# Dense edge counts made per edge tile, with 12 destinations and one product, in place of 80 buckets of 32 nodes

### Which function is being tuned?

```python
def _rgcn_layer(x, W, self_w, b, src, dst, edge_type, num_nodes):
    xW = jnp.einsum('ni,rio->rno', x, W)          # 8 relations, 256 x 256
    msg = xW[edge_type, src]
    agg = jax.ops.segment_sum(msg, dst, num_segments=num_nodes)
    return agg + x @ self_w + b
...
def _gcn_layer(h_in, W, b, src, dst, norm, deg_inv, n):
    h = h_in @ W
    msg = h[src] * norm[:, None]                  # norm from the degrees
    agg = jax.ops.segment_sum(msg, dst, num_segments=n)
    return agg + h * deg_inv[:, None] + b
...
x = x + _L0_gnn_ref(_layernorm(x), ..., edge_index, edge_type_8)   # two _rgcn_layer
x = x + _L0_ffn_ref(...)                                           # 8 experts, top 2
x = x + _L1_gnn_ref(_layernorm(x), edge_index, ...)                # three _gcn_layer
x = x + _L1_ffn_ref(...)                                           # 8 experts, top 2
```

### What was edited?

The counts are made per edge tile instead of per bucket. The destinations of one edge tile are taken relative to the tile's first node and are 12 wide, so the one-hot of (destination, source tile) pairs has 240 columns; one product per edge tile fills one bank, and VectorE adds it into one of three fp16 strips in SBUF, laid out by destination and then source tile, with a spill of 12 destinations that is merged into the next strip. 196 edge tiles are counted in the first layer and 125 in the second, spread over all 313 steps. ScalarE's copies of the banks are gone; the strips are cleared by DMA (19 clears of 128 x 1400 fp32) and the counts are zeroed once by GpSimd. The relation one-hots and their sums are 8 x 12 wide instead of 8 x 16, the pieces of zeros that clear the sums are 280 columns instead of 384, and the first layer makes 12 strips instead of 11. The convolutions and the degree products read the strips with a stride of 20 elements.

```diff
-NARROW = 32
-NARROWS = NPAD // NARROW
-PER = P // NARROW
-WINDOW = 6
-KEYS = TILES * NARROW
-KEYSTEP = 4096
-COUNTWORK = WINDOW * P + NPAD
...
-WIN = 16
+WIN = 12
 KEYROW = P + WIN
+SLOTW = REL * WIN
 SUMW = KD * REL * KEYROW
 SUMS = 3
 STEP = P * NODES // EDGES
 DRIFT = 32
-ZEROS = SUMW // KD // 3
-STRIPS_FIRST = 11
+PAIRS = WIN * TILES
+PAIRHOTS = 4
+COUNTROW = KEYROW * TILES
+COUNTS = 3
+SRCS = 6
+COUNTWORK = SRCS * P + COUNTS * COUNTROW // 2
+ZEROS = SUMW // KD // 4
+CLEARS = COUNTROW // 2 // ZEROS
+STRIPS_FIRST = 12
+COUNTED = 2
+TAKEN = 4
 SPACING = 7
-COUNTED = 5
-TAKEN = 10
...
@@ edge_layout @@
...
+                nc.gpsimd.memset(self.counts, 0.0)
...
+                step(v.scalar_tensor_tensor(out=count_offset, in0=third, scalar=-float(COUNTS * KEYROW), in1=count_offset, op0=ALU.mult, op1=ALU.add))
+                v.tensor_single_scalar(count_offset, count_offset, float(TILES), ALU.mult)
...
-                v.tensor_reduce(nmin, by_tile(narrowf), AX.X, ALU.min)
-                step(v.tensor_reduce(nmax, by_tile(narrowf), AX.X, ALU.max))
-                for c in range(ECH):
-                    v.tensor_scalar(narrows[c], self.iota[:, 0:NARROWS], nmin[:, c:c + 1], None, ALU.is_ge)
-                    last = v.tensor_scalar(narrows[ECH + c], self.iota[:, 0:NARROWS], nmax[:, c:c + 1], None, ALU.is_gt)
-                last.then_inc(compared, 1)
...
@@ relational_layer @@
...
+        counted = range(0, closed(STRIPS_FIRST - 1) + 1) if first else range(opened(STRIPS_FIRST), ETILES)
+        strips_closed = [b for b in range(TILES - 1) if closed(b) in counted] + [TILES - 1] * (not first)
...
+        def count_step(i):
+            return i * ETILES // len(counted)
...
+            return next((i for i in range(len(counted)) if count_step(i) == t - after), None)
+        def strip_cells(b, at, n):
+            begin = (b % COUNTS * KEYROW + at) * TILES
+            return counts[:, begin:begin + n * TILES]
...
+        def last_of(b):
+            return (closed(b) if b + 1 < TILES else ETILES - 1) - counted[0]
...
+        strips_cleared = [b for b in strips_closed if first or b + COUNTS < TILES]
...
+        def strip_done(eng, b):
+            if b + 1 < TILES:
+                eng.wait_ge(strip_merged, nth_strip(b) + 1)
+            else:
+                eng.wait_ge(count_added, len(counted))
...
-                    sp.wait_ge(bank_out, 2 * PER * (n + 1))
-                    sp.dma_start(self.tab_counts[b], strips[n % 2]).then_inc(strip_stored[n % 2], 16)
+                    strip_done(sp, b)
+                    sp.dma_start(self.tab_counts[b], strip_cells(b, 0, P)).then_inc(strip_stored[n % 2], 16)
+                def clear_strip(b):
+                    sp.wait_ge(strip_merged, nth_strip(b) + 1 if b in strips_closed else len(strips_closed))
+                    if b in strips_here:
+                        n = b - strips_here[0]
+                        sp.wait_ge(strip_stored[n % 2], 16 * (n // 2 + 1))
+                        sp.wait_ge(misc_full, nth["degree", b] + 1)
+                    begin = b % COUNTS * COUNTROW // 2
+                    to = self.counts[:, begin:begin + COUNTROW // 2].rearrange("p (a c) -> p a c", c=ZEROS)
+                    of = self.zero.rearrange("p (a c) -> p a c", a=1).broadcast_to([P, CLEARS, ZEROS])
+                    sp.dma_start(to, of).then_inc(counts_cleared[b % COUNTS], 16)
...
-                    to = self.onehots[:, h * GROUP * P:h * GROUP * P + len(tiles) * P]
+                    to = self.onehots[:, h * GROUP * SLOTW:(h * GROUP + len(tiles)) * SLOTW]
                     for j, t in enumerate(tiles):
-                        last = nc.scalar.activation(to[:, j * P:(j + 1) * P], self.iota[:, 0:P], ACT.Square, scale=-1.0, bias=self.rel[:, t:t + 1])
+                        last = nc.scalar.activation(to[:, j * SLOTW:(j + 1) * SLOTW], self.iota[:, 0:SLOTW], ACT.Square, scale=-1.0,
+                                                    bias=self.rel[:, t:t + 1])
...
-                def take_counts(i):
-                    b, q = buckets[i] // PER - strips_here[0], buckets[i] % PER
-                    act.wait_ge(count_full, (i + 1) * WINDOW)
-                    if q == 0 and b >= 2:
-                        act.wait_ge(strip_stored[b % 2], 16 * (b // 2))
-                    for g in range(2):
-                        to = strips[b % 2][:, g * (NPAD // 2):(g + 1) * (NPAD // 2)].rearrange("p (g c) -> p g c", c=P)
-                        nc.scalar.activation(to[:, :, q * NARROW:(q + 1) * NARROW], psC[g][:, 0:half].rearrange("p (g c) -> p g c", c=NARROW),
-                                             ACT.Copy).then_inc(bank_out, 1)
...
-                    v.tensor_tensor(to, to, psS[t % len(psS)][:, 0:KD * P].rearrange("p (s w) -> p s w", w=WIN), ALU.add).then_inc(added, 1)
+                    v.tensor_tensor(to, to, psS[t % len(psS)][:, 0:KD * SLOTW].rearrange("p (s w) -> p s w", w=WIN), ALU.add).then_inc(added, 1)
...
-                def count_hots(i, at, j):
+                def count_places_of(j):
+                    tiles = counted[j * GROUP:(j + 1) * GROUP]
+                    _, values = nc.values_load_multi_w_load_instructions(
+                        self.count_at[0:1, tiles[0]:tiles[-1] + 1], engines=[mybir.EngineType.DVE], min_val=0,
+                        max_val=((COUNTS - 1) * KEYROW + P - 1) * TILES,
+                        skip_runtime_bounds_check_because="edge_layout clamps each tile's first node to its drift")
+                    return values
+                def count_hots(i):
+                    if i >= PAIRHOTS:
+                        dve.wait_ge(count_full, i - PAIRHOTS + 1)
+                    t = counted[i]
+                    v.tensor_scalar(pair_hots[i % PAIRHOTS], places, self.key[:, t:t + 1], None, ALU.is_equal).then_inc(pair_hot, 1)
+                def source_hots(j):
+                    if j >= 2:
+                        dve.wait_ge(count_full, (j - 1) * SRCS)
+                    tiles = counted[j * SRCS:(j + 1) * SRCS]
+                    n = len(tiles)
+                    low = self.src_low[:, tiles[0]:tiles[-1] + 1].rearrange("p (s c) -> p s c", c=1).broadcast_to([P, n, P])
+                    lows = self.iota[:, 0:P].rearrange("p (s c) -> p s c", s=1).broadcast_to([P, n, P])
+                    v.tensor_tensor(src_hots[j % 2][:, 0:n * P].rearrange("p (s c) -> p s c", s=n), lows, low, ALU.is_equal).then_inc(src_hot, 1)
+                def add_counts(i, at):
+                    t = counted[i]
+                    to = counts[:, bass.ds(at, PAIRS)]
+                    dve.wait_ge(count_full, i + 1)
                     if i:
-                        dve.wait_ge(count_full, (i - 1) * WINDOW + j + 1)
-                    v.tensor_scalar(pair_hots[j], places, base[:, buckets[i]:buckets[i] + 1], self.key[:, bass.ds(at + j, 1)],
-                                    ALU.add, ALU.is_equal).then_inc(pair_hot, 1)
-                def first_of(i):
-                    return dve.value_load(self.window[0:1, buckets[i]:buckets[i] + 1], min_val=0, max_val=ETILES - WINDOW)
-                def source_hots(i, at):
-                    if i >= 2:
-                        dve.wait_ge(count_full, (i - 1) * WINDOW)
-                    low = self.src_low[:, bass.ds(at, WINDOW)].rearrange("p (s c) -> p s c", c=1).broadcast_to([P, WINDOW, P])
-                    v.tensor_tensor(src_hots[i % 2].rearrange("p (s c) -> p s c", s=WINDOW), places_low, low, ALU.is_equal).then_inc(src_hot, 1)
+                        dve.wait_ge(count_added, i)
+                    b = tile_at(closed, t - 1)
+                    if i and b is not None and b + 1 < TILES:
+                        dve.wait_ge(strip_merged, nth_strip(b) + 1)
+                    b = tile_at(opened, t)
+                    if b is not None and b - COUNTS in strips_cleared:
+                        dve.wait_ge(counts_cleared[b % COUNTS], 16 * clears_of(b - COUNTS))
+                    v.tensor_tensor(to, to, psC[i % 2][:, 0:PAIRS], ALU.add).then_inc(count_added, 1)
+                def merge_strip(b):
+                    dve.wait_ge(count_added, last_of(b) + 1)
+                    head = strip_cells(b + 1, 0, WIN)
+                    v.tensor_tensor(head, head, strip_cells(b, P, WIN), ALU.add).then_inc(strip_merged, 1)
...
+                    i = counted_at(t, 0)
+                    if i is not None:
+                        if i % SRCS == 0:
+                            source_hots(i // SRCS)
+                        count_hots(i)
+                    i = counted_at(t, TAKEN)
+                    if i is not None:
+                        if i % GROUP == 0:
+                            first_cells = count_places_of(i // GROUP)
+                        add_counts(i, first_cells[i % GROUP])
+                    b = strip_at(t, 0)
+                    if b is not None and b + 1 < TILES:
+                        merge_strip(b)
...
```

(118 more changed lines are left out.)

33 lines of the change are left out of this document (11 added, 22 removed).

### What did one profiled run look like?

The page is one execution under the profiler, slowest core; times in us unless marked ns, Lnnn a source line. Parts: engine busy times, 40 slices in busy tenths (PEclk is TensorE's granted clock), DMA queues, the critical chain, the costliest instruction groups (busy, mean ns, idle before and its releaser), DMA issues. The chain is left out here.

```text
span 2128.9 us, 36946 instructions
## 1 busy us (share of the span) xinstructions
PE 1836.7 (86%) x11232; PEld 1583.0 (74%) x11232; DVE 1382.1 (65%) x3275; ACT 865.0 (41%) x2016; POOL 906.9 (43%) x859
## 2 busy tenths in 40 slices
PE   3899899987999999837999994898998648999987
PEld 2788788875788888736888883787887647888866
DVE  5777777745888787554666664565455765777755
ACT  3655555415555445301333332454454321333322
POOL 4777777737777777602334331200000001333332
PEclk8999999997999999967999997899999856999999
DMA  6788787766888788766362423377676494224261
GB/s 207 245 273 268 250 278 257 259 227 205 273 266 275 252 261 285 262 226 259 95 218 44 132 40 86 137 252 243 211 247 205 161 349 163 41 41 132 47 211 20
DMA packets 190040, 420.62 MB, mean 198 GB/s; under 512 B 25476, under 2 KB 101232, under 8 KB 185712
## 3 DMA queue, kind: packets, MB, share of 16 engines
q1 hardware_dynamic: 139144, 308.52, 40.1%
q0 software_dynamic: 48096, 106.74, 20.4%
q10 hardware_dynamic: 2568, 2.56, 0.4%
HBM read 256.77 MB, written 113.77 MB: 174 GB/s over the span
## 5 line engine op out<-in xcount | busy, mean ns | idle before, releaser
L1440 PE MATMUL ps<-slots,rows 128*128 128x128 f32 x2504 | 381.8, 282 | 63.8 <-ACT slots L1265 31.0
L1440 PEld LDWEIGHTS ps<-slots,rows 128*128 128x128 f32 x2504 | 358.0, 197 | 99.8 <-ACT slots L1265 47.3
L1338 DVE TENSOR_TENSOR sums<-sums,ps 128x256 f32 x626 | 262.3, 419 | 198.7 <-PE ps L1440 181.1
L1469 PE MATMUL ps<-fixed,sums 128*128 128x256 f32 x1280 | 352.8, 388 | 12.1 <-DVE sums L1343 10.9
L1161 POOL DMA_INDIRECT rows<-tab_h,gidx_node x311 | 316.8, 1019 | 100.5 <-issue 90.9
L1161 POOL DMA_INDIRECT rows<-tab_x,gidx_node x305 | 310.3, 1017 | 95.7 <-issue 86.9
L2266 PE MATMUL ps<-ring,halves 128*128 x1128 | 291.4, 408 | 14.0 <-SPq L2228 10.3
L2382 ACT ACTIVATE x_all<-ps 128x512 f32<-128x512 f32 x188 | 113.3, 603 | 463.6 <-PE ps L2285 463.6
L2297 PE MATMUL ps<-ring,halves 128*128 x752 | 282.5, 409 | 4.0 <-DVE halves L2338 4.0
L1262 ACT ACTIVATE slots<-iota,dst_in_bucket 128x128 f32<-128x128 f32 x626 | 199.2, 390 | 166.3 <-PE ps L1440 137.7
L1927 PE MATMUL ps<-node_rows,blocks 128*128 128x512 f32 (+1 forms) x1200 | 259.0, 367 | 0.8 <-ACT blocks L1809 0.8
(11 more groups left out here) (262 smaller groups left out, 2664.0 us busy)
## 6 DMA issues: line engine op xcount, KB each, us to landing
ring<-split_weights SPq DMA_DIRECT2D x16, 4096.0 KB, 14.7
sums<-fixed SPq DMA_DIRECT2D x80, 576.0 KB, 4.9
split_weights<-fixed SPq DMA_DIRECT2D x176, 256.0 KB, 3.4
slots<-tab_counts SPq DMA_DIRECT2D x40, 640.0 KB, 4.1
fixed<-in_ffn_units SPq DMA_DIRECT2D x88, 256.0 KB, 4.4
split_weights<-weight_pieces SPq DMA_DIRECT2D x80, 256.0 KB, 2.5
tab_counts<-fixed SPq DMA_DIRECT2D x20, 640.0 KB, 5.1
strip<-tab_counts SPq DMA_DIRECT2D x20, 640.0 KB, 4.2
```

What stands on the lines that cost most here:

```text
L1338: v.tensor_tensor(to, to, psS[t % len(psS)][:, 0:KD * P].rearrange("p (s w) -> p s w", w=WIN), ALU.add).then_inc(added, 1)
L1440: last = t_.matmul(psS[t % len(psS)][:, k * P:(k + 1) * P], rows[:, s * D + k * P:s * D + (k + 1) * P], self.onehots[:, h * P:(h + 1) * P] ...
L1469: last = t_.matmul(to, lhs, weights[:, at:at + D], start=(n == 0), stop=(n == PRODUCTS - 1))
```

### What were the times without the change?

| what | value |
|---|---|
| time, median of 3 runs | 2124.09 us (2123.64 to 2125.57) |
| the profiled execution's span | 2128.9 us |
| TensorE matmul busy | 1836.7 us (86%) |
| VectorE busy | 1382.1 us (65%) |
| ScalarE busy | 865.0 us (41%) |
| GpSimd busy | 906.9 us (43%) |
| gathers of the relational layers, L1161 | 616, 627.1 us busy, first at 46.7 us, last at 894.3 us |
| one-hots of the counts, L1379, VectorE | 480, 221.2 us busy |
| products of the counts, L1489, TensorE | 960, 171.9 us busy |

### Did it help?

The edit cost 3.3% of the run time.

The changed kernel takes 2193.06 us (median of 4 runs, 2188.58 to 2202.75) against 2123.86 us before (4 runs): a ratio of 1.0332, 95% interval 1.0316 to 1.0349, or 69 us more. The forecast was 2118 us, 2102 to 2130.

What follows compares the result with a forecast made beforehand. GpSimd's gathers were taken to pace the relational layers; -8 us at gathers and -1 us of layout, against 0.7 us of degree product and 3 x 0.8 us of widening, summed to -6 us: 2118 us, range 2102 to 2130.

Steps and rivals of the forecast that it cites:

- None of this is on the path: Relational layers: work taken off TensorE, VectorE and ScalarE gains nothing directly, because the number of gathers stays 616.
- The rival that was named: 19 new clears and strided reads delay landings and stage ends, some 5 us each, gathers winning nothing: 2133 us; slower 0.20.
- forecast 129 us: TensorE's count products in the relational layers: 960 (171.9 us) become 321 of 240 columns, 43 us, so 129 us less.
- The quarter off the relation products: TensorE in the relational layers: narrower one-hots take up to a quarter of 381.8 us, 95 us, off the path.
- The faster gathers, -8 us: GpSimd's gathers: a fifth of the 43 us by which they exceed median and gap returns as VectorE's counting work lightens.
- 0.7 us there, for the last degree product: Tail of the second layer: the degree product of the last strip adds 0.7 us (13.0 us for 20 strips).
- The -1 us for the shorter layout: Before the first layer: the shorter layout gives about -1 us.
- The strided reads, "3 x 0.8 us": Convolutions: the first strided widening of each, if it doubles its 818 ns, adds 3 x 0.8 us.

### Why was the prediction wrong?

- **The main cause.** VectorE's sequencer loads the starting cells of the counts from SBUF, four 4-byte numbers at a time, once in four counted tiles. The row begins 4 bytes past a multiple of 16 bytes, counted from the row of the relation sums' starting cells, and the loads take 1.37 us at the median (up to 3.66 us), where those of the other row take 0.34 us. At the same time the change let TensorE's count product stand only 2 steps behind VectorE's one-hots and the addition 4 steps behind them, with two PSUM banks between product and addition (5 and 10 steps before). So the long loads stopped TensorE too: it waited 61.0 us for additions and 34.5 us for one-hots, and the last sums of the first layer ended 41 us after the start of its last gather, where it was 6 us before. Moving the row by 3 columns alone gave 59 of the 69 us back (2134.2 us); distances of 5 and 6 steps alone gave 61 us (2131.8 us); both together gave 2121.4 us, the time before. So the long loads cost 59 us at the short distances and 10 us at the longer ones. In the kernel before, a shift of its own row by one column cost 19 us.
- **"None of this is on the path": the step that failed.** The prediction said that GpSimd's gathers set the pace, and that the work of TensorE, VectorE and ScalarE is off the path because the number of gathers stays 616. The first half was right: in the kernel with both edits the gathers run through again. The second half put the new order of VectorE's work at nothing, and it cost the 69 us. TensorE and VectorE were indeed less busy in the changed kernel (83.8 and 62.7 us of 100 us in the first layer, against 94.3 and 75.6), and still late. Busy time didn't show it: a sequencer's register loads are not counted as busy, and an engine that waits in order isn't either. The diff did show where to look: a new load of registers in VectorE's order, and the two distances cut from 5 and 10 steps (COUNTED, TAKEN) to 2 and 4.
- **The rival that was named.** The prediction's way to a slower time was that 19 clears and strided reads delay landings and the ends of stages, some 5 us each in two layers and three convolutions' starts, 2133 us. Five times 5 us would be 2149 us, so that sum doesn't come out as written; and the clears are all there in the kernel with both edits, which takes the time of before.
- **The work taken off TensorE.** 80 of the forecast 129 us came off the count products (171.9 to 92.1 us). The quarter off the relation products did not come at all: with 96 columns instead of 128 they are busy 405.4 us instead of 381.8. The median duration is 275 ns both times, and so is the 192 ns of the weight load ahead of each, which has 128 columns as before; four pairs took 0.61 us before and 0.58 to 0.66 us after. The Trainium skill ("TensorE: Matmul & The Clock Gate", "Back-to-back issue gap") says that the spacing of such pairs is set by weight load and product together; the trace fits that, for the weight load stayed and the pairs hardly changed. That cost nothing: with both edits these products are busy 394.2 us, more than before, in the time of before.
- **The faster gathers, -8 us.** Right in kind and too small. With both edits the 305 gathers of the first layer span 392.7 us instead of 401.7, and the 311 of the second 399.6 instead of 410.5, so 20 us less; the time up to the first mixture is 11 us less, for either layer then takes about 3 us more from its last sums to the next gather (29.5 to 32.2 us and 72.9 to 75.5 us; the forecast had 0.7 us there, for the last degree product). In the changed kernel the gain was hidden behind TensorE. That VectorE's lighter counting work is the reason was not isolated. The -1 us for the shorter layout did not come (46.7 and 46.8 us to the first gather). That the kernel with both edits lies inside the forecast's range is in part luck: more came back at the gathers and in the last stretch, and more was lost at the strided reads.
- **The clock.** Between 90 and 440 us the granted clock fell from 0.98 to 0.93 of 2.4 GHz, and between 520 and 900 us from 0.99 to 0.89, in short drops to 1.2 GHz. With both edits it is 0.95 and 0.96. So the loss comes with a lower clock, and no run of the changed kernel parts the two. But it is not the main cause: in the kernel before, the shift by one column cost its 19 us with the clock at 0.99 and 0.98. And TensorE's products of the sums with the weights, which did not change (1,280 of 256 columns), were busy 352.8 us before, 387.8 us in the changed kernel and 378.4 us with both edits, so 26 of these 35 us stay where the time of before is reached again. The other 9 us, and 11 us at the relation products (405.4 against 394.2 us), are what the lower clock can have added there.
- **The strided reads, "3 x 0.8 us".** The term was mis-sized. ScalarE's widening of the strips to fp32 went from 1.27 to 2.64 us and VectorE's from 0.82 to 1.39 us, on each of 60 strips and not once per convolution, and the convolutions took 11.7 us more (319.2 to 330.9 us). Reading the strips as they lie brought them back to 320.0 us. The Trainium skill ("SBUF — State Buffer", "Specifications (TRN2)") says that SBUF is read in lines of 16 bytes and that each crossing to a new line costs; a step of 20 fp16 numbers, 40 bytes, does that, and the doubled copy agrees.
- **What stays open.** The last stretch became 11 us shorter with the change (444.6 to 433.4 us), and so it is with either edit and with both (433.6 to 436.3 us). There TensorE waits 3.3 us instead of 10.3 for the last refilled weights, and the drop of the clock at that wait lasts 3.4 us instead of 10.2. It reaches that wait 7 us, about one tile, later after the refill starts. Why was not tried. Nor was why a misplaced load takes up to 4.0 us, or why well placed ones take 0.61 us at the median in one kernel and 0.35 us in another; only the address and the distances were varied, and of the distances only both together.

### What carries over to other kernels?

Look at where a row begins that a sequencer reads four numbers at a time: 4 bytes off a multiple of 16 bytes from the row that read fast made the shortest of these loads nearly three times as long here. And look at the register loads of a trace, which no busy share contains. When work moves between engines, count how many steps each may run ahead of the other before and after: misplaced loads, 130 us of them in all, cost 10 us with the product 5 steps behind the one-hots and 59 us with 2. A stage paced by its gathers gave nothing back for less arithmetic, and it lost once in-order waits let another engine fall behind: the ring of 32 tiles took that up until the layer's end, where it had to be paid.

### What did the runs show of the hardware?

- A TENSOR_LOAD of four 4-byte numbers from SBUF takes 0.34 us at least where its row begins as before, and 0.96 us at least 4 bytes further on: 0.345 to 0.978 us at the median from one column of shift in the kernel before, with a tail to 3.99 us against 1.65 us.
- ScalarE copies 128 x 1280 fp16 to fp32 in 1.27 us when they lie together and in 2.64 us with a step of 40 bytes; VectorE in 0.82 and 1.39 us.
- The one-column products of the degrees (L1543), whose weights have that step, take 163 ns a weight load instead of 96 ns, and 26.6 us busy instead of 13.0.
- A product of 128 rows in fp32 with 96 columns instead of 128 behind a weight load of 128 columns has the same median duration, 275 ns.
